# Splitting q and k transposed by a DMA instead of TensorE, and projecting q and k two batches ahead

## The chip, the cores and the metric

The kernel runs on one core of a Trainium2 chip. TensorE (PE) multiplies matrices out of SBUF into PSUM and can transpose 128x128 blocks against an identity matrix; VectorE (DVE), ScalarE (ACT) and GpSimd (POOL) work element by element; SyncE (SP) issues DMAs in the order of its program. The engines run side by side, each in its own program order, and wait for each other through semaphores. The metric is the device time of one execution in microseconds (us), the median over runs; lower is better.

## The reference

The model is an audio tower: a tokenizer (a convolution over the wave and a projection), then latent attention, then a mixture of experts. What matters here is the attention of the middle part, for 16 batches of 128 tokens with 16 heads of width 16:

```python
q = jnp.concatenate([q_c, _apply_rope(q_e, cos, sin)], axis=-1)
k = jnp.concatenate([k_c, _apply_rope(k_e, cos, sin)], axis=-1)
scores = jnp.einsum('bhqd,bhkd->bhqk', q, k) * scale
scores = jnp.where(causal[None, None], scores, -jnp.inf)
att = jax.nn.softmax(scores, axis=-1)
y = jnp.einsum('bhqk,bhkd->bhqd', att, v)
h = h + y.transpose(0, 2, 1, 3).reshape(b, t, c) @ Wc
```

The input of the attention is the layer norm of h; q, k and v are linear in it. After it the second layer norm, a router that picks the 512 best tokens of each of 8 experts, and the experts' two matrix products follow. They are not touched by the change.

## The kernel before

**Number format.** For accuracy close to float32 each operand of a large product is split into a high and a low float16 part, and three products are added (high times high, high times low, low times high). For the scores this is done inside one contraction: `parts` holds, for each token (partition) and each of the 32 q and k heads, a slot of 64 float16 numbers with the high and low parts of the 16 channels side by side. The whole tile is 128x2048 float16, 512 KB. The scores need q and k with the channels on the partitions, so `parts` must be transposed: 16 blocks of 128x128, two heads to a block, 8 blocks of q into `qT` and 8 of k into `kT`.

**Attention as a software pipeline.** Each engine runs `step(b, p)` once for each batch b from 0 to 15 (steps 2 and on in a loop of two steps, the last ones written out). p is the parity of b, which picks one of two buffers. Step b holds three batches' work:

- *the body*, batch b: `scores_for_max` (L514, scores with queries on the partitions, in two halves of 8 heads, in the PSUM tiles `ring[0]` and `ring[1]`), `row_max` on DVE (L813), `split_max` and `max_t` (the maxima transposed), `save_mT` on ACT, `scores_t` (L529, scores again, keys on the partitions, less the maxima), and three exponentials on ACT: `exp_high` (L1230) and `exp(b, 0)` of the first half, `exp(b, 1)` of the second (L1236).
- *the front*, batch n = b + 1: `xhat_t` (the normalised input transposed), `high_xT` and `low_xT` (its split), the projections `qk` (L484) and `v` (L489), `save_qk` and `rope`, `high_q` and `split_qk` (L783, which fill `parts`), `high_v` and `low_v`, then `qk_t` (L493), which transposes the 16 blocks on TensorE into the PSUM banks `front` and `qk_ps`, and `save_qkT` on DVE (L799) and `save_kT` on ACT (L1217), which copy them to `qT` and `kT`.
- *the tail*, batch o = b - 1: `high_p` (L807, DVE) and `low_p` (POOL), which split the exponentials, `values`, `divide`, `yn_t`, `save_ynT` (ACT), `out_proj` (L561) and `add_attention` (L841).

`norm1(b + 2)` normalises the input of the batch after. There is one `parts` tile, so `split_qk` and `high_q` of a batch wait until the transpose of the batch before has read it.

**Queues.** ACT's order within a step is `high_xT`, `save_qk`, `save_mT`, `high_v`, `high_q`, `exp_high`, `exp(b, 0)`, `save_ynT`, `save_kT`, `exp(b, 1)`. DVE's is `high_p`, `low_xT`, `row_max` twice, `split_max`, `rope`, `divide`, `split_qk`, `low_v`, `norm1`, `stats`, `save_qkT`, `add_attention`. SP issues the loads of the weights at the start, then the first expert's weights, then one store of 128 rows of the result after each step.

## Time and profile before

| what | value |
|---|---|
| median of 3 runs | 470.28 us (469.56 to 471.12) |
| the profiled execution's own time | 471.62 us |
| its span | 469.8 us |
| PE busy | 386.1 us (82%) |
| DVE busy | 347.8 us (74%) |
| ACT busy | 238.0 us (51%) |
| POOL busy | 209.0 us (44%) |
| mean granted TensorE clock | 0.892 of 2.4 GHz |
| DMA packets | 22318, 36.95 MB |

The page divides the span into 40 slices of 11.7 us:

```profile
## 2 busy tenths in 40 slices
PE   5986998999999999757223139999999999999993
PEld 3443665666665666436222024858585857676662
DVE  1888788888888888767899644868686868666641
ACT  2735555666655566413300017574849394939440
POOL 2203543334444334409910051658484838480613
PEclk9988899999999999855555558999999999999998
DMA  8950000000000000000050520272736364554413
```

Each digit is the busy share of a slice in tenths. The tokenizer and the weights of the projections fill the first three slices, the 16 steps of the attention the slices 4 to 17, the router and the choice of tokens those up to 23, the experts the rest. A share of busy time does not say which engine ends a step: on a chain of waits through several engines none of them need be busy all the time. PEclk is the clock that TensorE was granted, and the DMA row shows that the 16 DMA engines are all but idle in the attention.

### The profile page before, as it was taken

To read this page: it belongs to the slowest core of one execution; us is meant where nothing else is said; L and a number is where in the kernel's file an instruction comes from. 1 tells how busy PE (TensorE), PEld (TensorE's weight loads), DVE (VectorE), ACT (ScalarE), POOL (GpSimd) and SP (SyncE) were. 2 spreads that over 40 slices of the span, in tenths; PEclk is the share of its full clock that TensorE was granted. 3 is DMA by queue.
4 is the path that set the end of the run, shared out by engine and by line. 5 is a ranking of instruction groups with operands and counts; after the bars stand their busy time and mean duration, and the time that the engine had idled before them with its cause. 6 is when DMAs were issued, how large, how long until landed. Compare 5 with 4: busy or idle time off the path is not lost. (4 is left out here: it accounts for less than half of the span.)

```text
span 469.8 us, 11188 instructions
## 1 busy us (share of the span) xinstructions
PE 386.1 (82%) x4188; PEld 255.6 (54%) x4188; DVE 347.8 (74%) x788; ACT 238.0 (51%) x381; POOL 209.0 (44%) x159
## 2 busy tenths in 40 slices
PE   5986998999999999757223139999999999999993
PEld 3443665666665666436222024858585857676662
DVE  1888788888888888767899644868686868666641
ACT  2735555666655566413300017574849394939440
POOL 2203543334444334409910051658484838480613
PEclk9988899999999999855555558999999999999998
DMA  8950000000000000000050520272736364554413
GB/s 261 335 182 1 15 13 13 11 11 11 11 22 11 11 11 13 13 22 2 0 186 0 179 70 24 53 217 59 213 66 206 85 194 120 155 144 113 45 12 34
DMA packets 22318, 36.95 MB, mean 79 GB/s; under 512 B 1841, under 2 KB 18226, under 8 KB 21682
## 3 DMA queue, kind: packets, MB, share of 16 engines
q1 hardware_dynamic: 16146, 28.05, 17.8%
q0 software_dynamic: 6144, 8.52, 10.1%
q8 instruction: 18, 0.29, 0.2%
q14 instruction: 10, 0.08, 0.1%
HBM read 28.11 MB, written 8.45 MB: 78 GB/s over the span
## 5 line engine op out<-in xcount | busy, mean ns | idle before, releaser
L372 POOL TENSOR_TENSOR ph<-pT,ph 128x1024 f16<-128x1024 f32 x31 | 66.0, 2130 | 109.3 <-ACT pT L1239 96.8
L688 PE MATMUL ring<-kT,wh 128*128 128x512 f16 x384 | 87.9, 388 | 1.4 <-DVE kT L1146 1.4
L1392 POOL DMA_INDIRECT out<-parts,token_of x32 | 69.1, 2159 | 34.4 <-DVE parts L1162 29.9
L1385 POOL DMA_INDIRECT got<-token_rows,token_of x32 | 39.6, 1237 | 84.2 <-issue 39.4
L1350 ACT ACTIVATE xwin<-ring,b1e 128x512 f16<-128x512 f32 x64 | 44.0, 687 | 58.1 <-PE ring L688 56.8
L1151 DVE TENSOR_TENSOR xwin<-pT,xwin 128x512 f16<-128x512 f32 x64 | 44.1, 691 | 39.4 <-ACT pT L1355 39.3
L688 PEld LDWEIGHTS ring<-kT,wh 128*128 128x128 f16 x384 | 37.6, 99 | 46.1 <-issue 3.6
L1355 ACT ACTIVATE pT<-ring,b1e 128x512 f32<-128x512 f32 x64 | 43.5, 679 | 0.0
L707 PE MATMUL ring<-wh,xwin 128*128 128x256 f16 x384 | 43.2, 273 | 0.0
L707 PEld LDWEIGHTS ring<-wh,xwin 128*128 128x128 f16 x384 | 37.5, 98 | 4.4
L818 DVE TENSOR_REDUCE front<-ring 128x8 f32<-128x1024 f32 x32 | 37.7, 1225 | 0.2 <-issue 0.2
L1239 ACT ACTIVATE pT<-ring,lift 128x1024 f32<-128x1024 f32 x32 | 36.0, 1126 | 0.0
L895 DVE SCALAR_TENSOR_TENSOR wh<-stage,wh 128x1024 f16<-128x1024 f32 x28 | 34.0, 1215 | 0.0
L1259 ACT ACTIVATE wh<-stage 128x1024 f16<-128x1024 f32 x32 | 31.2, 1068 | 0.0
L1192 ACT ACTIVATE kT<-v_ps 128x512 f16<-128x512 f32 x8 | 4.8, 597 | 49.6 <-PE v_ps L676 49.6
L652 PE MATMUL front<-reach,ones_bf 128*128 128x56 bf16 x160 | 10.9, 229 | 22.9 <-DVE reach L1056 22.9
L481 PE MATMUL qk_ps<-wqkv,xT 128*128 128x512 f16 x96 | 25.8, 410 | 0.6 <-DVE wqkv L757 0.6
L549 PE MATMUL tail<-vv,ph 128*128 128x17 f16 x256 | 22.7, 173 | 4.0 <-DVE resid L843 2.5
L1203 ACT ACTIVATE qk<-qk_ps 128x256 f32<-128x256 f32 x16 | 6.1, 383 | 38.9 <-PE qk_ps L481 38.9
L549 PEld LDWEIGHTS tail<-vv,ph 128*128 128x128 f16 x256 | 20.1, 96 | 8.1 <-issue 6.5
L707 PE MATMUL front<-wh,xwin 128*128 128x256 f16 x192 | 22.6, 273 | 1.7 <-issue 0.7
L564 PE MATMUL tail<-later,ynT 128*128 128x256 f32 x64 | 18.9, 420 | 4.5 <-ACT ynT L1192 4.5
(216 smaller groups left out, 843.7 us busy)
## 6 DMA issues: line engine op xcount, KB each, us to landing
stage<-in_w SPq DMA_DIRECT2D x16, 1024.0 KB, 6.2
stage<-in_wd SPq DMA_DIRECT2D x3, 1024.0 KB, 11.3
token_rows<-rows SPq DMA_DIRECT2D x1, 2112.0 KB, 8.2
out<-resid SPq DMA_DIRECT2D x16, 128.0 KB, 1.7
b<-in_b SPq DMA_DIRECT2D x1, 1024.0 KB, 18.8
later<-in_later SPq DMA_DIRECT2D x1, 777.0 KB, 15.8
xwin<-in_xwin SPq DMA_DIRECT2D x2, 384.0 KB, 8.9
early<-in_early SPq DMA_DIRECT2D x1, 644.0 KB, 13.2
```

What stands on the lines that cost most here:

```text
L372: e.tensor_tensor(ph[:, 1, h, :], pT[:, h, :], ph[:, 0, h, :], ALU.subtract).then_inc(p_lo[half], 1)
L549: mm(o, ph[:, 0, n, :], vv[p][:, 0, h, :], start=True, stop=False)
L688: x = mm(o, W1[p][i][:, k, f * P:(f + 1) * P], gT[j][:, k, :], start=n == 0, stop=n == len(split_terms) - 1)
L707: x = mm(o, hid[i][:, f, t * P:(t + 1) * P], W2[p][j][:, f, :], start=n == 0, stop=n == len(terms) - 1)
L818: ve.tensor_reduce(negmax[:, 8 * half:8 * half + 8], ring[half][:, :].rearrange("q (h k) -> q h k", h=8), AX.X, ALU.max, negate=True).then ...
L895: x = ve.scalar_tensor_tensor(lo, src, WSCALE, hi, ALU.mult, ALU.subtract)
L1151: tt(hid[1][:, f, :], relu[:, f % 4, :], hid[0][:, f, :], ALU.subtract).then_inc(hid_lo, 1)
L1239: sc.activation(flat(pT[:, 8 * half:8 * half + 8, :]), ring[half][:, :], ACT.Exp, bias=lift[:, :]).then_inc(exp_done[half], 1)
L1350: sc.activation(hid[0][:, f, :], h1, ACT.Relu, bias=bias, scale=1.0 / WSCALE).then_inc(hid_hi, 1)
L1355: sc.activation(relu[:, f % 4, :], h1, ACT.Relu, bias=bias, scale=1.0 / WSCALE).then_inc(relu_done, 1)
L1385: gp.indirect_dma_start(got[p][:, t, :], None, table, bass.IndirectOffsetOnAxis(ap=token_of[:, e, t:t + 1], axis=0)).then_inc(got_in, 16)
L1392: gp.indirect_dma_start(out_rows, bass.IndirectOffsetOnAxis(ap=token_of[:, e, t:t + 1], axis=0), contrib[:, t, :], None, compute_op=ALU.ad ...
```

## The change

`qk_t`, `save_qkT` and `save_kT` are gone. SP issues one DMA for each batch, `transpose_parts`, that reads `parts` (128x2048 float16) and writes its 16 transposed blocks straight into SBUF, into `qkT[p]`, of which `qT[p]` and `kT[p]` are now the two halves. It waits for `parts_ready` and `q_lo` (the batch has been split) and for `T_ready[1]` of batch n - 2 (the last read of the buffer that it overwrites). `split_qk` and `high_q` of the next batch now wait for this DMA to have landed (`qkT_in`), and so does `scores_for_max` of its own batch.

The front of step b is now batch b + 2 for everything up to `parts`, and batch b + 1 for v alone (`v`, `high_v`, `low_v`); `norm1` is of batch b + 3. `xT` therefore has two buffers. The first two batches' q and k are made ahead of step 0, and the last two steps have no front. The wait for the roots of the later batches' variances (`first_root`) moves from step 2 to step 1. The stores of the result, a loop before, are written out and stand between the transposes in SP's queue, store n - 4 ahead of transpose n; the load of the first expert's weights stands behind the transpose of batch 1.

```diff
 def build(nc, a, out, table):
-        ident_h = sb("ident_h", [P, P], F16)
...
-        xT = sb("xT", [P, 2, CT, P], F16)
+        xT = [sb(f"xT{i}", [P, 2, CT, P], F16) for i in range(2)]
...
-        qT = [sb(f"qT{i}", [P, HP, P], F16) for i in range(2)]
-        kT = [sb(f"kT{i}", [P, HP, P], F16) for i in range(2)]
+        qkT = [sb(f"qkT{i}", [P, 2 * HP, P], F16) for i in range(2)]
+        qT = [t[:, 0:HP, :] for t in qkT]
+        kT = [t[:, HP:, :] for t in qkT]
...
-        qkT_ready = sem("qkT_ready")
-        kT_saved = sem("kT_saved")
-        qT_saved = sem("qT_saved")
+        qkT_in = sem("qkT_in")
...
         def _(sp):
-            sp.wait_ge(wd_lo, 24 // WCHUNK)
-            sp.dma_start(w1s, a["w1"][0].rearrange("(k p) f -> p k f", p=P)).then_inc(w1_in, 16)
-            sp.dma_start(w2s, a["w2"][0].rearrange("(f p) c -> p f c", p=P)).then_inc(w2_in, 16)
-            with sp.Fori(0, NB) as b:
+
+            def transpose_parts(n, p):
+                sp.wait_ge(parts_ready, at(n, 1))
+                sp.wait_ge(q_lo, at(n, 1))
+                sp.wait_ge(T_ready[1], at(n, -1))
+                sp.dma_start_transpose(qkT[p][:, :, :], flat(parts[:, :, :])).then_inc(qkT_in, 16)
+
+            def store_rows(b):
...
         def _(sp):
-                sp.dma_start(out_rows[bass.ds(b * P, P), :], resid[:, bass.ds(b, 1), :]).then_inc(resid_out, 16)
+                sp.dma_start(out_rows[b * P:(b + 1) * P, :], resid[:, b, :]).then_inc(resid_out, 16)
+
+            for n in range(4):
+                transpose_parts(n, n % 2)
+                if n == 1:
+                    sp.wait_ge(wd_lo, 24 // WCHUNK)
+                    sp.dma_start(w1s, a["w1"][0].rearrange("(k p) f -> p k f", p=P)).then_inc(w1_in, 16)
+                    sp.dma_start(w2s, a["w2"][0].rearrange("(f p) c -> p f c", p=P)).then_inc(w2_in, 16)
+            for n in range(4, NB):
+                store_rows(n - 4)
+                transpose_parts(n, n % 2)
+            for b in range(NB - 4, NB):
+                store_rows(b)
...
             def xhat_t(b):
-                pe.wait_ge(qT_saved, 2 * b)
+                pe.wait_ge(xT_lo, b)
+                pe.wait_ge(mT_saved, at(b, -2))
...
-            def project(o, b, cols):
+            def project(o, b, p, cols):
...
-                    x = mm(o, xT[:, i, k, :], wqkv[:, j, k, cols], start=n == 0, stop=n == len(split_terms) - 1)
+                    x = mm(o, xT[p][:, i, k, :], wqkv[:, j, k, cols], start=n == 0, stop=n == len(split_terms) - 1)
...
-            def qk(b):
+            def qk(b, p):
...
-                pe.wait_ge(kT_saved, 2 * b)
-                project(qk_ps[:, :], b, slice(0, 2 * C)).then_inc(qk_ready, 1)
+                pe.wait_ge(rope_done, b)
+                project(qk_ps[:, :], b, p, slice(0, 2 * C)).then_inc(qk_ready, 1)
...
-            def v(b):
+            def v(b, p):
...
         def _(pe):
-                project(v_ps[:, 0:C], b, slice(2 * C, 3 * C)).then_inc(v_ready, 1)
-
-            def qk_t(b):
-                pe.wait_ge(parts_ready, at(b, 1))
-                pe.wait_ge(q_lo, at(b, 1))
-                split = flat(parts[:, :, :])
-                for bank, first in ((front, 0), (qk_ps, HP)):
-                    o = bank[:, :].bitcast(F16)
-                    for i in range(HP):
-                        x = tr(o[:, i * P:(i + 1) * P], split[:, (first + i) * P:(first + i + 1) * P], ident_h[:, :])
-                x.then_inc(qkT_ready, 1)
+                project(v_ps[:, 0:C], b, p, slice(2 * C, 3 * C)).then_inc(v_ready, 1)
...
             def scores_for_max(b, p, half):
-                pe.wait_ge(kT_saved, at(2 * b, half + 1))
-                pe.wait_ge(qT_saved, at(2 * b, half + 1))
+                pe.wait_ge(qkT_in, at(16 * b, 16))
...
-            def step(b, p, has_front=True, has_tail=True, has_conv=False):
-                n, o = at(b, 1), at(b, -1)
+            def step(b, p, has_front=True, has_v=True, has_tail=True, has_conv=False):
+                n, o = at(b, 2), at(b, -1)
...
-                    qk(n)
-                if has_front:
-                    v(n)
+                    qk(n, p)
+                if has_v:
+                    v(at(b, 1), 1 - p)
...
-                if has_front:
-                    qk_t(n)
-                if has_tail:
...
         def _(pe):
-            qk(0)
+            qk(0, 0)
...
-            pe.wait_ge(bf_ready, 1)
-            qk_t(0)
+            xhat_t(1)
+            qk(1, 1)
...
-            v(0)
+            v(0, 0)
...
+            pe.wait_ge(bf_ready, 1)
...
-            with pe.Fori(2, NB - 3, 2) as b:
+            with pe.Fori(2, NB - 5, 2) as b:
...
-            step(NB - 2, 0)
-            step(NB - 1, 1, has_front=False)
+            step(NB - 4, 0)
+            step(NB - 3, 1)
+            step(NB - 2, 0, has_front=False)
+            step(NB - 1, 1, has_front=False, has_v=False)
...
-            def low_xT(b):
+            def low_xT(b, p):
...
-                tt(flat(xT[:, 1, :, :]), front[:, 0:C], flat(xT[:, 0, :, :]), ALU.subtract).then_inc(xT_lo, 1)
+                tt(flat(xT[p][:, 1, :, :]), front[:, 0:C], flat(xT[p][:, 0, :, :]), ALU.subtract).then_inc(xT_lo, 1)
...
             def split_qk(b):
-                ve.wait_ge(qkT_ready, b)
+                ve.wait_ge(qkT_in, 16 * b)
...
-            def save_qkT(b, p):
-                ve.wait_ge(qkT_ready, at(b, 1))
-                ve.wait_ge(T_ready[1], at(b, -1))
-
-                for i in range(0, HP, HP // 2):
-                    pairs, cols = slice(i, i + HP // 2), slice(i * P // 2, (i + HP // 2) * P // 2)
-                    cp(flat(qT[p][:, pairs, :]), front[:, cols].bitcast(F16)).then_inc(qT_saved, 1)
-
...
             def row_max(b, half):
-                    ve.wait_ge(qT_saved, at(2 * b, 2))
+                    ve.wait_ge(xT_lo, min(b + 3, NB) if isinstance(b, int) else b + 3)
...
-            def step(b, p, has_front=True, has_tail=True, has_next=True, has_stats=True, has_conv=False,
+            def step(b, p, has_front=True, has_v=True, has_tail=True, has_next=True, has_stats=True, has_conv=False,
...
-                n, o = at(b, 1), at(b, -1)
+                n, o = at(b, 2), at(b, -1)
...
-                    low_xT(n)
+                    low_xT(n, p)
...
-                    low_v(n, 1 - p)
+                if has_v:
+                    low_v(at(b, 1), 1 - p)
...
-                    norm1(at(b, 2))
+                    norm1(at(b, 3))
...
-                if not has_front:
+                if not has_v:
...
-                if has_front:
-                    save_qkT(n, 1 - p)
...
         def _(ve):
-            low_xT(0)
+            low_xT(0, 0)
+            norm1(1)
...
+            low_xT(1, 1)
+            norm1(2)
...
-            save_qkT(0, 0)
-            low_v(0, 0)
-            norm1(1)
+            rope(1)
...
+            low_v(0, 0)
+            split_qk(1)
...
-            step(1, 1, has_stats=False)
-            step(2, 0, has_root=True)
-            step(3, 1)
-            with ve.Fori(4, NB - 3, 2) as b:
+            step(1, 1, has_stats=False, has_root=True)
+            with ve.Fori(2, NB - 5, 2) as b:
...
-            step(NB - 2, 0, has_next=False)
-            step(NB - 1, 1, has_front=False, has_next=False)
+            step(NB - 4, 0)
+            step(NB - 3, 1, has_next=False)
+            step(NB - 2, 0, has_front=False, has_next=False)
+            step(NB - 1, 1, has_front=False, has_v=False, has_next=False)
...
-            def high_xT(b):
+            def high_xT(b, p):
...
-                sc.wait_ge(v_ready, b)
-                copy(flat(xT[:, 0, :, :]), front[:, 0:C]).then_inc(xT_hi, 1)
+                sc.wait_ge(v_ready, at(b, -1))
+                copy(flat(xT[p][:, 0, :, :]), front[:, 0:C]).then_inc(xT_hi, 1)
...
             def high_q(b):
-                sc.wait_ge(qkT_ready, b)
+                sc.wait_ge(qkT_in, 16 * b)
...
-            def save_kT(b, p):
-                sc.wait_ge(qkT_ready, at(b, 1))
-                sc.wait_ge(T_ready[1], at(b, -1))
-
-                for i in range(0, HP, HP // 2):
-                    pairs, cols = slice(i, i + HP // 2), slice(i * P // 2, (i + HP // 2) * P // 2)
-                    copy(flat(kT[p][:, pairs, :]), qk_ps[:, cols].bitcast(F16)).then_inc(kT_saved, 1)
-
...
-            def step(b, p, has_front=True, has_tail=True, has_conv=False):
-                n, o = at(b, 1), at(b, -1)
-                if has_front:
-                    high_xT(n)
+            def step(b, p, has_front=True, has_v=True, has_tail=True, has_conv=False):
+                n, o = at(b, 2), at(b, -1)
...
+                    high_xT(n, p)
...
+                if has_v:
+                    high_v(at(b, 1), 1 - p)
...
-                    high_v(n, 1 - p)
...
-                if has_front:
-                    save_kT(n, 1 - p)
...
         def _(sc):
-            high_xT(0)
+            high_xT(0, 0)
...
-            save_kT(0, 0)
+            high_xT(1, 1)
+            save_qk(1)
...
+            high_q(1)
...
-            with sc.Fori(2, NB - 3, 2) as b:
+            with sc.Fori(2, NB - 5, 2) as b:
...
-            step(NB - 2, 0)
-            step(NB - 1, 1, has_front=False)
+            step(NB - 4, 0)
+            step(NB - 3, 1)
+            step(NB - 2, 0, has_front=False)
+            step(NB - 1, 1, has_front=False, has_v=False)
...
         def _(gp):
-            gp.tensor_copy(ident_h[:, :], ident)
```

Three places in the order of the instructions. ACT's step in the loop, before (an even step; `parts` is `high_q`, `ph` is `exp_high`, the two `pT` are the other exponentials, `kT` is `save_kT`):

```order
L1192 ACTIVATE xT<-front 128x256
L1203 ACTIVATE qk<-qk_ps 128x32x8
L1192 ACTIVATE mT<-front 128x128
L1192 ACTIVATE vv<-v_ps 128x16x16
L1192 ACTIVATE parts<-qk 128x32x16
L1233 ACTIVATE ph<-ring,lift 128x1024
L1239 ACTIVATE pT<-ring,lift 128x1024
L1244 REGISTER_ALU
L1192 ACTIVATE ynT<-tail 128x256
L1192 ACTIVATE kT<-qk_ps 128x512 x2
L1239 ACTIVATE pT<-ring,lift 128x1024
```

and the same step of the changed kernel:

```order
L1190 ACTIVATE xT<-front 128x256
L1199 REGISTER_ALU
L1201 ACTIVATE qk<-qk_ps 128x32x8
L1190 ACTIVATE mT<-front 128x128
L1190 ACTIVATE vv<-v_ps 128x16x16
L1211 REGISTER_ALU
L1190 ACTIVATE parts<-qk 128x32x16
L1223 ACTIVATE ph<-ring,lift 128x1024
L1229 ACTIVATE pT<-ring,lift 128x1024
L1234 REGISTER_ALU
L1190 ACTIVATE ynT<-tail 128x256
L1229 ACTIVATE pT<-ring,lift 128x1024
```

The two copies of `kT` between the exponentials are gone; `xT`, `qk` and `parts` belong to a batch one later than before, `vv` to the same as before.

TensorE from the second scores of one step to the first scores of the next, in the loop, before (`mT,pick` subtracts the maxima, `mask_kq` masks, `early,yn` is `yn_t`, `later,ynT` is `out_proj`):

```order
L537 MATMUL ring<-qT,kT 128x128 x8
L537 MATMUL ring<-mT,pick 128x128 x8
L509 MATMUL ring<-mask_kq,ident_bf 64x512 x4
L558 MATMUL tail<-early,yn 128x128 x2
L500 MATMUL front<-ident_h,parts 128x128 x8
L500 MATMUL qk_ps<-ident_h,parts 128x128 x8
L564 MATMUL tail<-later,ynT 128x256 x2
L516 REGISTER_ALU
L521 MATMUL ring<-kT,qT 128x128 x8
L509 MATMUL ring<-mask_qk,ident_bf 64x512 x4
```

and in the changed kernel:

```order
L541 MATMUL ring<-qkT 128x128 x8
L541 MATMUL ring<-mT,pick 128x128 x8
L514 MATMUL ring<-mask_kq,ident_bf 64x512 x4
L562 MATMUL tail<-early,yn 128x128 x2
L568 MATMUL tail<-later,ynT 128x256 x2
L521 ISA
L525 MATMUL ring<-qkT 128x128 x8
L514 MATMUL ring<-mask_qk,ident_bf 64x512 x4
```

The 16 transposes between `yn_t` and `out_proj` are gone, and nothing has taken their place.

SP's queue in the changed kernel, from the last load of the start on (`stage<-in_w` is the first expert's weights):

```order
L383 DMA later<-in_later 128x1554
L383 DMA b<-in_b 128x2048
L402 DMA_TRANSPOSE qkT<-parts 128x16x128 x2
L412 DMA stage<-in_w 128x2x1024
L413 DMA stage<-in_w 128x8x256
L402 DMA_TRANSPOSE qkT<-parts 128x16x128 x2
L406 DMA out<-resid 128x256
L402 DMA_TRANSPOSE qkT<-parts 128x16x128
L406 DMA out<-resid 128x256
L402 DMA_TRANSPOSE qkT<-parts 128x16x128
```

Before, the two loads of `stage` came straight behind `b`, and behind them the 16 stores. Each transpose is one DMA instruction.

## Rows read from the trace of the kernel before

**Rows 1.** Stretches between `row_max` starts: busy by engine (instructions), PE clock, DMA, GB/s.

```profile
34.08:46.59 12.51, 8.73 (x97) 4.66 (x95) 10.48 (x37) 6.53 (x12) 3.77 (x2) 0.88 0.00 1
46.59:58.15 11.56, 11.24 (x161) 6.97 (x158) 8.45 (x22) 6.26 (x11) 5.85 (x17) 0.83 0.04 14
58.15:180.48 122.33, 114.17 (x1794) 74.98 (x1791) 104.85 (x265) 75.15 (x132) 51.06 (x25) 1.00 0.04 13
180.48:190.21 9.73, 8.88 (x146) 5.83 (x142) 8.00 (x22) 5.88 (x10) 4.04 (x2) 1.00 0.03 9
190.21:271.45 81.24, 33.95 (x459) 25.40 (x455) 65.10 (x183) 12.93 (x19) 31.55 (x34) 0.54 0.18 60
```

**Rows 2.** DVE timeline, step 8's end: start, us, engine, line, operation, count [idle before].

```profile
124.85 0.42 DVE L792 TENSOR_TENSOR parts<-qk,parts 128x256 f16<-128x256 f32 x1
...
126.43 0.76 DVE L805 COPY qT<-front 128x512 f16<-128x512 f16 x2
127.96 0.42 DVE L843 TENSOR_TENSOR resid<-tail,resid 128x256 f32 x1 [0.78 <-PE tail L564]
128.64 0.69 DVE L811 CAST ph<-pT 128x1024 f16<-128x1024 f32 x1 [0.25 <-ACT pT L1239]
129.30 0.42 DVE L762 TENSOR_TENSOR xT<-front,xT 128x256 f16<-128x256 f32 x1
129.64 1.22 DVE L818 TENSOR_REDUCE front<-ring 128x8 f32<-128x1024 f32 x1
```

**Rows 3.** ACT timeline of the same step.

```profile
123.67 0.63 ACT L1192 ACTIVATE parts<-qk 128x512 f16<-128x512 f32 x1
124.23 1.11 ACT L1233 ACTIVATE ph<-ring,lift 128x1024 f16<-128x1024 f32 x1
...
126.24 0.38 ACT L1192 ACTIVATE ynT<-tail 128x256 f32<-128x256 f32 x1
126.50 1.09 ACT L1192 ACTIVATE kT<-qk_ps 128x512 f16<-128x512 f16 x2
127.46 1.15 ACT L1239 ACTIVATE pT<-ring,lift 128x1024 f32<-128x1024 f32 x1
```

**Rows 4.** TensorE timeline, the end of the same step.

```profile
125.32 0.62 PE L500 MATMUL front<-ident_h,parts 128*128 128x128 f16 x8
125.78 0.61 PE L500 MATMUL qk_ps<-ident_h,parts 128*128 128x128 f16 x8
126.68 1.13 PE L564 MATMUL tail<-later,ynT 128*128 128x256 f32 x4 [0.28 <-ACT ynT L1192]
127.74 0.40 PE L521 MATMUL ring<-kT,qT 64*128 64x128 f16 x8
```

**Rows 5.** DMA queue of SP, and issues: count, KB of each, median us to landing.

```profile
q1 hardware_dynamic: 16146, 28.05, 17.8%
...
token_rows<-rows SPq DMA_DIRECT2D x1, 2112.0 KB, 8.2
out<-resid SPq DMA_DIRECT2D x16, 128.0 KB, 1.7
...
rows<-in_front_w SPq DMA_DIRECT2D x1, 512.0 KB, 3.7
```

**Rows 6.** Timeline of the start: DVE (batch 0 split, first `row_max`, `norm1` in step 1).

```profile
28.51 0.42 DVE L792 TENSOR_TENSOR parts<-qk,parts 128x256 f16<-128x256 f32 x1
...
34.08 2.36 DVE L818 TENSOR_REDUCE front<-ring 128x8 f32<-128x1024 f32 x2
...
53.91 0.41 DVE L765 TENSOR_SCALAR xhat<-resid,mv,rstd 128x256 f32<-128x256 f32 x1
```

**Rows 7.** The same start: TensorE, step 1's first scores and projection.

```profile
44.00 0.61 PE L521 MATMUL ring<-kT,qT 64*128 64x128 f16 x8 [3.04 <-DVE qT L805]
...
47.51 2.72 PE L481 MATMUL qk_ps<-wqkv,xT 128*128 128x512 f16 x6
```

**Rows 8.** The same start: the last operation of the roots on POOL.

```profile
50.95 0.21 POOL L364 TENSOR_TENSOR rstd<-rstd,newton 128x12 f32<-128x12 f32 x1
```

More of the change, by code:

```diff
@@ L612, in _ @@
             pe.wait_ge(eff_saved, 2)
-            qk(0)
+            qk(0, 0)
             effective(2)
             conv(6)
+            xhat_t(1)
+            qk(1, 1)
+            pe.wait_ge(eff_saved, 3)
+            v(0, 0)
+            pe.wait_ge(h_saved, PAIRS - 1)
             pe.wait_ge(bf_ready, 1)
-            qk_t(0)
-            pe.wait_ge(eff_saved, 3)
-            v(0)
-            pe.wait_ge(h_saved, PAIRS - 1)
             pe.wait_ge(pick_ready, 1)
@@ L961, in _ @@
             low_eff(2)
+            low_xT(1, 1)
+            norm1(2)
             conv_stats(2)
-            save_qkT(0, 0)
+            rope(1)
+            conv_stats(3)
             low_v(0, 0)
-            norm1(1)
-            conv_stats(3)
+            split_qk(1)
             conv_stats(4)
```

## The prediction

> **What bounds the kernel now.** I read the windows first [rows 1]. The changed code lies in the 16 steps of the attention, between the first `row_max` at 34.08 us and about 200 us; the stretch from 190.21 to the experts at 271.45 holds none of it, and starts when the attention ends, so what the attention gains or loses goes to the end of the span one for one. From step 2 to step 14 there are 12 steps in 122.33 us: 10.19 us a step. TensorE is busy for 114.17 of them and DVE for 104.85, ACT and POOL far less, and TensorE's clock is at its upper level (1.00). No engine is full, so a chain through several engines sets the step.
>
> The timelines of one step show that chain [rows 2 to 4]. ACT runs without a gap from `high_q` (123.67) over `exp_high` (124.23), the exponential of heads 0 to 7, the `ynT` copy (126.24), the two `kT` copies (126.50, 1.09 us) to the last exponential, 127.46 to 128.61. DVE's `high_p` waits 0.25 us for just that and starts at 128.64; `low_xT` follows, and the next step's `row_max` starts at 129.64. A second chain runs beside it and is nearly as late: `ynT` at 126.24, `out_proj` at 126.68 (it waits 0.28 us for `ynT`), `add_attention` at 127.96, for which DVE waits 0.78 us. `high_p` could start as soon as that is under way for 0.34 us, at 128.30.
>
> **The removed work.** TensorE loses 16 transposes a step (0.62 and 0.61 us, from 125.32 to about 126.4 [rows 4]). They stand in a gap: `out_proj` behind them waits for ACT anyway. Worth nothing by themselves. DVE loses the `qT` copies, 0.76 us from 126.43; behind them DVE waits for TensorE until 127.96, so this wait grows to 1.5 us: nothing. ACT loses the `kT` copies, and here the last exponential moves up by 0.96 us (127.46 less 126.50) and ends at about 127.65. What is late next is the second chain: `high_p` at 128.30 in place of 128.64. The gain is 0.34 us a step, not the 0.76 to 1.23 us that any one engine sheds. `low_xT` needs `xT`'s high part; the scores that precede its transposes on TensorE no longer wait for `kT` (they start behind `out_proj`, some 0.3 us earlier than 127.74), so it keeps pace. Period: 10.19 - 0.34 = 9.85 us. Over the 12 steps to step 14 that is 4.1 us, and 0.35 us more in step 14.
>
> **The added DMA.** No row shows a DMA that transposes. Let D be its time from issue to landing. It moves 512 KB in pieces of 256 bytes, 2048 of them. From below: a load of 512 KB lands after 3.7 us, a store of 128 KB after 1.7 us [rows 5]. By pieces: the table's store, 16x128 = 2048 rows of 1056 bytes, lands after 8.2 us. From above: SP's queue moved 16146 packets in 17.8% of 16 engines' 469.8 us, 0.083 us each; 2048 of them on 16 engines are 128 x 0.083 = 10.6 us. I take 5.5 us: pieces a quarter as long as the table's rows should fall nearer to the load of the same size; both ends stay for the range.
>
> The Trainium skill (DMA: Bandwidth & Descriptors, Latency and other measured facts) gives 261 GB/s for one measured DMA transpose, and about 2 us fixed for a DMA; an estimate from it is 2.0 + 2.0 = 4.0 us, below my value and with the same sum. No run here shows it yet.
>
> **Where D is hidden, and to which length.** Transpose n is issued at the end of step n - 2 (about 125.3: `parts` ends at 124.85 + 0.42 [rows 2]) and its own scores come more than a step later. But `parts` is one tile: `high_q` of the next batch waits for the landing, and it comes 9.85 - 1.6 = 8.2 us after the issue. Behind `high_q` on ACT stands `exp_high`, which is on the chain; behind `split_qk` on DVE stand `low_v`, `norm1` and `add_attention`. While D is under about 8.2 us nobody waits in a steady step. Above it the transposes form a chain of their own: landing, `high_q` and `split_qk` (123.67 to 125.27, 1.6 us), issue (0.1), D again: D + 1.7 us a batch.
>
> **The start.** Transpose 0 is issued at about 29.2 us (`parts` of batch 0 ends at 28.93 [rows 6]; one more `norm1` ahead of it costs 0.3 us). With D = 5.5 it lands at 34.7, batch 1 is split at 36.3, then statistics (0.7) and `low_xT`: first `row_max` at 37.3 in place of 34.08, 3.2 us late. Step 0 gives most of it back. It took 12.51 us with DVE busy for 10.48 [rows 1], because TensorE waited 3.04 us for the `qT` copy before step 1's scores [rows 7]; that wait is gone, and DVE's 10.48 less 0.76 plus 0.5 us between instructions is 10.2 us: step 1 starts at 47.5, 0.9 us late. Step 1 took 11.56 us at clock 0.83, against 10.19 at 1.00, its projection 2.72 us long. With less idle time on TensorE before it I count half of these 1.37 us as recovered. Step 2 starts within 0.3 us of 58.15; I take no difference. The new wait for the roots in step 1: POOL ended them at 51.16 [rows 8] and will end some 3 us later, at 54.1; `norm1` comes 7.3 us into the step (53.91 less 46.59), at 54.8. No wait, by 0.7 us. The first expert's weights go into the queue ahead of transpose 2 and land within about 7 us, by 43, when that transpose is issued.
>
> **Sum.** 0 at the start, -4.1, -0.35, and nothing in step 15, where no `kT` copy stood: -4.5 us. The profiled execution took 471.62 us, so 467.1; it lies 1.3 us above the median of 470.28. On the median: 465.8, predicted 466. The case's own range is 463.5 (all of step 1's 1.37 us, an earlier `low_xT`) to 468.5 (a late start, roots that wait).
>
> **Rivals.**
> *The start eats the gain.* With D between 6.5 and 8.1 us steady steps are free, but the first two splits wait. At 7.5: transpose 1 lands at 45.9, `exp_high` of step 0 follows 0.56 us later and step 1 starts 5.06 us after that, at 51.5; step 2 at 61.4, 3.2 us late; sum 3.2 - 4.45: 469 us.
> *No gain.* The chain through `out_proj` may be tighter than read, or a transfer beside the copies slow them; then steps stay at 10.19 and the start costs up to 1: 470.3 to 471.3 us. For it: only 0.34 us separates the two chains.
> *The transpose is too long (slower).* Mechanism: the reuse of `parts`. Transpose n lands at 29.2 + n(D + 1.7) + D. Step 13 holds the last front, behind transpose 14; step 14's `row_max` starts 5.6 us after its landing: 29.2 + 14(D + 1.7) + D + 5.6 = 58.6 + 15D. Before it was 180.48. So it decides from D = 8.1 us, and each us above costs 15. At the table's 8.2: 181.6, 471 us. At 10.6: 217.6, less 0.35, so 507 us. For it: small pieces, and 8.2 is right at the limit. Against it: a quarter of the bytes.
> *Block after block (slower).* If each of the 16 blocks goes like a DMA of its own, at 1.7 us each as the smallest repeated DMA here, D = 27.2 and step 14 starts at 467: 757 us. Against it: one instruction, no reason in a row for serial work. The Trainium skill (VectorE: DVE Perf Modes, The three transpose paths) puts one 128x128 block at 1309 ns by DMA against 390 ns on TensorE; an estimate from it for 16 in a row is 20.9 us, 662 us in all. It is the page that speaks against this change; no run here shows it yet.
> *The clock (slower).* TensorE was busy for 93% of the steady stretch; without the transposes it is (9.51 - 1.1) / 9.85 = 85%. If its clock fell as in step 1, a step would take 1.37 us more: 12 x (1.37 - 0.34) = +12.4, 483 us. Against it: step 14 with 8.88 of 9.73 busy kept 1.00 [rows 1].
>
> **Chances and range.** Forecast 0.47, start eats the gain 0.12, no gain 0.08, transpose too long 0.19, block after block 0.07, clock 0.07. What a measurement of this kernel can tell from no change is about 0.3%, 1.4 us. Faster by more: 0.47 and half of the second case, 0.53. Within: 0.06 + 0.08 = 0.14. Slower: 0.33. The range goes from 463 to 507, the upper bound of D by copying; outside lie block after block and a little of the rest, under 0.15. The likeliest case's own range stands above.
>
> **What would show it.** In the changed profile: landings of the DMA from `parts` to `qkT` near 5.5 us, and under 8; `row_max` starts 9.85 us apart; ACT's `high_q` waits for DVE's rope and not for a DMA; DVE waits about 1.5 us for `out_proj` ahead of `add_attention`; first `row_max` near 37.3, step 2 near 58; PE clock 1.00 to the end of step 14. I am wrong if `high_q` or `split_qk` wait for the DMA in every step, or if steps shorten by clearly more or less than 0.34 us.

## The result, and the profile after

The changed kernel takes 472.1 us (470.89 to 473.72, 17 runs), the kernel before beside it on the same chip 470.28 us (468.92 to 471.69, 17 runs). The ratio is 1.0043, with a 95% interval of 1.003 to 1.0056: slower by about 0.4%, where the forecast was 1% faster. The time lies inside the forecast's wide range (463 to 507), but on the other side of no change and outside the range given for the likeliest case (463.5 to 468.5). The profiled execution took 472.48 us (before 471.62).

The windows view of the changed kernel, the stretches that answer to [rows 1], with the same columns (busy by engine, PE clock, DMA share, GB/s). The last three are steps 1, 2 to 13 and 14:

```profile
36.47:47.49 11.02, 9.17 (x106) 4.61 (x107) 9.97 (x34) 5.45 (x10) 2.51 (x2) 0.81 1.06 285
47.49:57.92 10.43, 8.62 (x128) 5.21 (x127) 8.01 (x19) 5.30 (x9) 7.79 (x17) 0.96 0.32 65
57.92:182.00 124.08, 101.19 (x1582) 63.24 (x1579) 97.12 (x239) 63.55 (x107) 50.44 (x24) 1.00 0.31 63
182.00:192.27 10.27, 7.95 (x130) 5.26 (x126) 5.38 (x12) 4.07 (x6) 4.26 (x2) 0.83 0.05 14
```

The work went away as planned: in the steady stretch PE is busy for 101.19 us in place of 114.17, DVE for 97.12 in place of 104.85, ACT for 63.55 in place of 75.15 [rows 1]. Yet the stretch is 1.75 us longer (124.08 against 122.33).

Where the difference arises, read from the starts of `row_max` in the DVE timelines of both kernels:

| part | before, us | after, us | difference |
|---|---|---|---|
| start of step 0 | 34.08 | 36.47 | +2.39 |
| steps 0 and 1 | 12.51, 11.56 | 11.02, 10.43 | -2.62 |
| steps 2 to 12 (11 steps) | 112.22 (10.20 each) | 114.50 (10.41 each) | +2.28 |
| step 13 | 10.11 | 9.58 | -0.53 |
| step 14 | 9.73 | 10.27 | +0.54 |
| start of step 15 | 190.21 | 192.27 | +2.06 |

The start, which I feared, costs nothing in the end: step 2 begins 0.23 us earlier than before, which is less than two profiles of the same engine work differ (step 2 of e3 below, whose engines do what those of the kernel before do, begins at 57.76). The steady steps are where the forecast failed: they should have become 0.34 us shorter and became 0.21 us longer. At the end of the span +0.9 of the +2.06 us is left in the two profiled executions (470.7 against 469.8) and 1.8 in the medians. The work behind the start of step 15 is the same in every kernel here (but for the dummy of e6), and yet takes 279.6 us in the profile before, 278.4 in the one after, and 277.8 to 279.3 in those of e1 to e6; why it spreads is open.

Step 13 is shorter because step 14 has no front any more: `low_xT` no longer stands between `high_p` and `row_max`. DVE at the start of step 13 and of step 14, changed kernel:

```profile
170.74 0.98 DVE L807 CAST ph<-pT 128x1024 f16<-128x1024 f32 x1
171.86 0.42 DVE L766 TENSOR_TENSOR xT<-front,xT 128x256 f16<-128x256 f32 x1
172.42 2.36 DVE L814 TENSOR_REDUCE front<-ring 128x8 f32<-128x1024 f32 x2
...
181.09 0.98 DVE L807 CAST ph<-pT 128x1024 f16<-128x1024 f32 x1
182.00 2.35 DVE L814 TENSOR_REDUCE front<-ring 128x8 f32<-128x1024 f32 x2
```

From `high_p` to `row_max` it is 1.68 us with `low_xT` (and the wait for it, see e1) and 0.91 without. In the kernel before this happens only once, at the start of step 15.

The DVE timeline of the changed kernel, end of step 8, which answers to [rows 2] (start, us, engine, line, operation, count, idle before):

```profile
128.94 0.42 DVE L839 TENSOR_TENSOR resid<-tail,resid 128x256 f32 x1 [1.69 <-PE tail L568]
129.29 0.87 DVE L807 CAST ph<-pT 128x1024 f16<-128x1024 f32 x1
130.28 0.42 DVE L766 TENSOR_TENSOR xT<-front,xT 128x256 f16<-128x256 f32 x1
130.84 2.36 DVE L814 TENSOR_REDUCE front<-ring 128x8 f32<-128x1024 f32 x2
```

ACT of the same step ([rows 3] before):

```profile
127.23 0.38 ACT L1190 ACTIVATE ynT<-tail 128x256 f32<-128x256 f32 x1
127.49 1.12 ACT L1229 ACTIVATE pT<-ring,lift 128x1024 f32<-128x1024 f32 x1
129.87 0.38 ACT L1190 ACTIVATE xT<-front 128x256 f16<-128x256 f32 x1 [1.25 <-PE front L486]
```

and TensorE ([rows 4] before):

```profile
127.66 1.13 PE L568 MATMUL tail<-later,ynT 128*128 128x256 f32 x4 [1.27 <-ACT ynT L1190]
128.72 0.40 PE L525 MATMUL ring<-qkT 64*128 64x128 f16 x8
...
129.39 0.44 PE L486 MATMUL front<-early,xhat 128*128 128x128 f32 x2
```

Several things can be read here. The wait of `high_p` for ACT is gone; it starts right behind `add_attention`, as forecast, but takes 0.87 us in place of 0.69. This is the end of the first of the loop's two steps. At the end of the second `high_p` takes 0.69 us, but starts 0.58 us behind the start of `add_attention` in place of 0.34, with no wait that the profile shows:

```profile
139.32 0.42 DVE L839 TENSOR_TENSOR resid<-tail,resid 128x256 f32 x1 [1.69 <-PE tail L568]
139.90 0.69 DVE L807 CAST ph<-pT 128x1024 f16<-128x1024 f32 x1
```

Either way part of the gain is gone. `low_xT` starts no earlier: a chain of `out_proj` (127.66), the first scores (128.72), the mask, the two transposes of `xhat` (129.39), ACT's `high_xT` (129.87) holds it until 130.28. And `row_max` starts 0.56 us behind `low_xT`, before 0.34.

Measured from the start of the step's own `row_max` (119.51 before, 120.46 after), the places where the two kernels could differ:

| operation | before | after |
|---|---|---|
| `ynT` copy on ACT | 6.73 | 6.77 |
| `out_proj` | 7.17 | 7.20 |
| first scores of the next step | 8.23 | 8.26 |
| transposes of `xhat` | 8.90 | 8.93 |
| `high_p` | 9.13 | 8.83 |
| `low_xT` | 9.79 | 9.82 |
| `row_max` of the next step | 10.13 | 10.38 |

The row that the prediction leaves out stands in ACT's timeline of the kernel before. First TensorE's two transposes of `xhat`, then the copy that waits for them:

```profile
128.41 0.44 PE L471 MATMUL front<-early,xhat 128*128 128x128 f32 x2
128.88 0.38 ACT L1192 ACTIVATE xT<-front 128x256 f16<-128x256 f32 x1 [0.28 <-PE front L471]
```

The copy ends at 129.26, and `low_xT` started at 129.30, just where `high_p` made way for it. Two chains ended there within 0.04 us of each other, and the change cut one of them.

The DMA of the changed kernel: the new transposes with the median time from issue to landing in us, and the shortest, median and longest of the 16 landings:

```profile
qkT<-parts SPq DMA_TRANSPOSE x16, 4.3
...
DMA to landing us min/median/max: 4.2/4.3/5.2
```

D is 4.3 us, and never over 5.2. In the steady steps nothing waits for it.

### The profile page after: what moved, and what is told of

It is laid out like the page before. It is cut to its first block and busy times, and to the rows that moved or that the text cites. A ratio compares the mean times of both kernels' runs of the same rounds, so it can differ in the third digit from the quotient of the medians.

```text
span 470.7 us, 10483 instructions
## 1 busy us (share of the span) xinstructions
PE 370.8 (79%) x3932; PEld 241.1 (51%) x3932; DVE 339.3 (72%) x756; ACT 223.2 (47%) x349; POOL 209.0 (44%) x158
## 2 busy tenths in 40 slices
DMA packets 55601, 45.38 MB, mean 96 GB/s; under 512 B 35121, under 2 KB 51506, under 8 KB 54962
## 5 line engine op out<-in xcount | busy, mean ns | idle before, releaser
L692 PE MATMUL ring<-qkT,wh 128*128 128x512 f16 x384 | 87.7, 387 | 1.4 <-DVE qkT L1144 1.4
L692 PEld LDWEIGHTS ring<-qkT,wh 128*128 128x128 f16 x384 | 37.6, 99 | 45.9 <-issue 3.3
L1190 ACT ACTIVATE qkT<-v_ps 128x512 f16<-128x512 f32 x8 | 4.8, 598 | 49.6 <-PE v_ps L680 49.6
L839 DVE TENSOR_TENSOR resid<-tail,resid 128x256 f32 (+1 forms) x16 | 6.8, 424 | 28.1 <-PE tail L568 28.0
```

What stands on the lines that cost most here:

```text
L692: x = mm(o, W1[p][i][:, k, f * P:(f + 1) * P], gT[j][:, k, :], start=n == 0, stop=n == len(split_terms) - 1)
```

## The experiments

In the edits `a` stands for the changed kernel as the base, `b` for the kernel before. Two theories stood at the beginning. *The own wait*: `row_max` in the changed kernel waits for `xT_lo`, a semaphore that DVE's own `low_xT` just ahead of it raises, so DVE can't begin one instruction before the other has ended. *The traffic*: 33,283 more packets (55601 against 22318) slow the copies and casts in SBUF.

### e1: the own wait taken out (base a)

`row_max` writes into the bank `front` that `low_xT` has read; DVE's program order already puts the one behind the other.

```diff
                     ve.wait_ge(mst_ready, b)
-                    ve.wait_ge(xT_lo, min(b + 3, NB) if isinstance(b, int) else b + 3)
                 ve.tensor_reduce(negmax[:, 8 * half:8 * half + 8],
```

> The changed kernel without the wait of row_max on xT_lo, its own engine's semaphore. Theory A (the own wait costs): in the changed profile row_max starts 0.56 us after low_xT, before it started 0.34 us after it; without the wait 0.34 us again, so 0.22 us less in each of 14 steps, 3.1 us: steps of 10.12 us, 469.0 us in all. Theory B (the DMA traffic of the transposes slows the engines or the copies, and the wait only sits beside it): no change, 472.1 us.

Measured: 468.99 us (468.16 to 472.9, 12 runs) beside 470.89; ratio 0.9973, 0.9953 to 0.9993. DVE's timeline of it, the same place:

```profile
126.95 0.87 DVE L807 CAST ph<-pT 128x1024 f16<-128x1024 f32 x1
127.95 0.42 DVE L766 TENSOR_TENSOR xT<-front,xT 128x256 f16<-128x256 f32 x1
128.29 2.35 DVE L813 TENSOR_REDUCE front<-ring 128x8 f32<-128x1024 f32 x2
```

`row_max` is 0.34 us behind `low_xT` again and the steps take 10.16 and 10.24 us in turn, where the kernel before has 10.13 and 10.25; over steps 2 to 12 that is 10.19 against 10.20. So one wait turns the change from a small gain (0.3%) into a loss. The 0.34 us a step that I had forecast is still not there: of the 2.09 us by which this profile is ahead of the one before at the start of step 15, 1.22 lie before step 2 and 0.70 in steps 13 and 14.

### e2: the same wait put into the kernel before (base b)

```diff
                     ve.wait_ge(qT_saved, at(2 * b, 2))
+                    ve.wait_ge(xT_lo, min(b + 2, NB) if isinstance(b, int) else b + 2)
                 ve.tensor_reduce(negmax[:, 8 * half:8 * half + 8],
```

> The kernel before with the one wait added: row_max waits until low_xT of the same step has ended (xT_lo). Theory A: row_max starts 0.56 us behind low_xT in place of 0.34, 15 steps x 0.22 = 3.3 us more, 473.6 us. Theory B: no change, 470.3 us.

Measured: 473.48 us (8 runs), ratio 1.0066, 1.0039 to 1.0092. DVE:

```profile
131.18 0.42 DVE L762 TENSOR_TENSOR xT<-front,xT 128x256 f16<-128x256 f32 x1
131.71 2.36 DVE L819 TENSOR_REDUCE front<-ring 128x8 f32<-128x1024 f32 x2
```

The distance is 0.53 us in place of 0.34, and the steps take 10.31 and 10.48 us. With no DMA in play the same wait costs the same: the theory holds from both sides.

### e3: the DMA transposes alone (base b)

The kernel before, unchanged in its work, with 16 more DMA transposes of a constant tile (a part of the projections' weights, 128x2048 float16) into a tile that nobody reads, one in each step, issued where the changed kernel issues its own in a steady step (5.60 us behind the start of `row_max`, there 5.78).

```diff
+            for b in range(NB):
+                sp.wait_ge(T_ready[1], b + 1)
...
+                sp.dma_start_transpose(dump[:, :, :], wqkv[:, :, :, :].rearrange("p i k c -> p (i k c)")[:, 0:16 * P]).then_inc(dumped, 16)
```

> The kernel before with a DMA transpose of the same size (128x2048 float16, SBUF to SBUF) in each step, issued at the same place (when the second scores are done), of a constant tile into a spare tile that nobody reads; nobody but SP waits for it. Theory A: traffic alone costs nothing, 470.3 us, no duration changes. Theory B: the traffic stretches copies and matmuls, 472 us or more, steps 0.15 us or more longer.

Measured: 470.57 us (12 runs), ratio 0.9997, 0.9977 to 1.0017; steps of 10.13 and 10.25 us. Its DMA view:

```profile
dump<-wqkv SPq DMA_TRANSPOSE x16, 3.6
```

SP's queue moves the same number of packets and bytes as in the changed kernel, and the steady stretch takes the same busy time on every engine (PE 104.67 us in steps 2 to 12 against 104.66, DVE 96.14 against 96.15, ACT 68.95 against 68.89). The traffic costs nothing that can be resolved here; that theory falls, and with it the "beside the copies" half of the rival *no gain*.

### e4: the transposes of `xhat` moved ahead of `out_proj` (base a, without the own wait)

This tests that the chain from `out_proj` to `low_xT` is what holds the step. `xhat_t` of the next step's front goes between `yn_t` and `out_proj`, into TensorE's idle time of 1.27 us.

```diff
-                if has_front:
-                    xhat_t(n)
                 scores_for_max(b, p, 1)
...
                     yn_t(o)
+                if has_next:
+                    xhat_t(at(b, 3))
+                if has_tail:
                     out_proj(o)
```

> The changed kernel without the own wait, and with the two transposes of xhat for the next step's front moved on TensorE from between the two first scores to the idle 1.27 us ahead of out_proj. Theory A2 (beside the own wait, low_xT is held by the chain out_proj, first scores, xhat's transposes, high_xT, which ends at 9.79 us of the step as before): the chain goes, low_xT follows high_p at about 9.6, row_max at 9.9; steps of 9.9 to 9.95 us, 12 x 0.2 less than e1: 466.5 us. If low_xT is held by high_p alone (0.87 us long beside POOL, in place of 0.69): as e1, 469.0 us.

Measured: 465.91 us (465.36 to 467.37, 6 runs), ratio 0.9896, 0.9871 to 0.992. Steps of 9.94 and 10.00 us. With the second chain out of the way, the first shows its gain, 0.23 us a step of the 0.34 (10.19 to 9.96 over steps 2 to 12).

### e5: `high_xT` and `low_xT` into the gaps too (base a, on top of e4)

On ACT `high_xT` goes ahead of `exp(b, 1)`, on DVE `low_xT` ahead of `add_attention`, where DVE idled for 1.69 us.

```diff
                     high_p(o)
-                if has_front:
-                    low_xT(n, p)
                 row_max(b, 0)
...
                     early_roots()
+                if has_next:
+                    low_xT(at(b, 3), 1 - p)
                 if has_tail:
...
                     save_ynT(o)
+                if has_next:
+                    high_xT(at(b, 3), 1 - p)
                 exp(b, 1)
```

> As e4 (no own wait, xhat's transposes ahead of out_proj), and both halves of the split of xT moved with them: high_xT on ACT ahead of the last exponential, low_xT on DVE into its 1.69 us wait ahead of add_attention. Theory A2: row_max then follows high_p directly, about 0.34 us earlier than in e4: steps of 9.6 us, 462 us. The last exponential ends 0.26 us later, at 8.55 us of the step, still ahead of add_attention's end. If the last exponential or the first scores hold row_max after all: steps stay at 9.9 to 10.0, 466 us.

Measured: 463.04 us (461.46 to 464.22, 6 runs) beside 470.72; ratio 0.9826, 0.9795 to 0.9856. DVE:

```profile
121.98 0.42 DVE L768 TENSOR_TENSOR xT<-front,xT 128x256 f16<-128x256 f32 x1 [0.66 <-ACT xT L1192]
123.01 0.42 DVE L840 TENSOR_TENSOR resid<-tail,resid 128x256 f32 x1 [0.60 <-PE tail L568]
123.35 0.87 DVE L809 CAST ph<-pT 128x1024 f16<-128x1024 f32 x1
124.14 2.35 DVE L815 TENSOR_REDUCE front<-ring 128x8 f32<-128x1024 f32 x2
```

Between `high_p` and `row_max` nothing stands any more; steps take 9.62 and 9.65 us, 0.34 less than in e4, which is the distance from `low_xT` to what follows it. This version beats both kernels.

### e6: a dummy projection in the last two steps (base a, on top of e5)

Step 14 of the changed kernel has no front and its clock is 0.83 in the profile (before 1.00 [rows 1]); in e5 it is 0.71, and the step takes 10.65 us. Here steps 14 and 15 project q and k once more, into a bank that nobody reads.

```diff
+                if not has_front:
+                    pe.wait_ge(rope_done, NB)
+                    for m, (i, j, k) in enumerate(split_terms):
+                        mm(qk_ps[:, :], xT[1][:, i, k, :], wqkv[:, j, k, 0:2 * C], start=m == 0, stop=m == len(split_terms) - 1)
```

> e5 with the projection of q and k computed once more, for nobody, in steps 14 and 15, which have no front. Theory C (the clock of TensorE falls in step 14 in many executions because the work of the front has moved two steps ahead: 0.83 and a step of 10.27 us in the changed profile, 1.00 and 9.57 in e1's): the clock stays at 1.00 and 0.5 us is gained in the median. If the clock does not matter there: no change against e5, or 0.3 us more for the added work.

Measured: 461.93 us (460.97 to 463.58, 6 runs), ratio 0.9814, 0.9785 to 0.9842. Step 14 of e5 and then of e6, windows:

```profile
172.16:182.81 10.65, 8.69 (x121) 5.38 (x119) 5.16 (x12) 4.18 (x6) 4.27 (x3) 0.71 0.04 14
```

```profile
172.35:181.91 9.56, 8.13 (x136) 5.11 (x132) 5.37 (x12) 4.06 (x6) 4.25 (x2) 1.00 0.06 17
```

With more work on TensorE the step is 1.09 us shorter, at clock 1.00. But this is one profile beside one, and the profile of e1, whose step 14 has neither a front nor the dummy, kept the clock too:

```profile
178.55:188.12 9.57, 6.84 (x130) 4.54 (x127) 5.39 (x13) 4.06 (x6) 4.25 (x2) 1.00 0.05 15
```

So did that of e9 (9.58 us at 1.00). Without a front the clock was below 1.00 in the profiles of the changed kernel, e4 and e7 (0.83), e5 and e10 (0.71) and e8 (0.74, where it was down to 0.78 in the step before already), and at 1.00 in e1 and e9; with a front or the dummy it was 1.00 in all four (before, e2, e3, e6). That the missing front lets the clock fall fits this, and it doesn't force it. What is shown is the price: the same step takes 9.57 us at 1.00 (e1) and 10.27 at 0.83. In the medians e6 is 1.1 us ahead of e5, but the intervals of the two overlap, so a gain of the whole kernel is not shown.

### e7 and e8: the transpose made two and three times as long (base a)

Ahead of each transpose SP issues one (e7) or two (e8) into a tile that nobody reads, and waits for the landing of each. That makes D about 8.6 and 13 us and tests the formula of the rival *the transpose is too long*.

```diff
+                for i in range(1):
+                    sp.dma_start_transpose(dump[:, :, :], flat(parts[:, :, :])).then_inc(dumped, 16)
+                    sp.wait_ge(dumped, 16 * (1 * n + i + 1))
                 sp.dma_start_transpose(qkT[p][:, :, :], flat(parts[:, :, :])).then_inc(qkT_in, 16)
```

> The changed kernel with each transpose behind a dummy of the same size of the same tile, whose landing SP waits for first: D of 8.7 us in place of 4.3. By the chain through the one parts tile (58.9 + 15 D for step 14's row_max, 0.3 later start than forecast): 189.4 us against 182.0, so 7.4 us more, 479.5 us, most of it in the first steps since D + 1.7 = 10.4 is just a step. If only the scores two steps later wait for the transpose: 472 to 474 us.

> As e7 with two dummies, D of 13.1 us. By the chain through parts: D + 1.7 = 14.8 us a step, row_max of step 14 at 58.9 + 15 x 13.1 = 255 us, 73 us more, 545 us. If only the scores wait: the transpose has more than a step, some 10 to 20 us more in all.

Measured for e7: 487.26 us (2 runs), ratio 1.0345, 1.0295 to 1.0395. The first three `row_max` of e7, DVE timeline:

```profile
40.73 2.36 DVE L819 TENSOR_REDUCE front<-ring 128x8 f32<-128x1024 f32 x2
55.00 2.36 DVE L819 TENSOR_REDUCE front<-ring 128x8 f32<-128x1024 f32 x2
70.55 1.23 DVE L819 TENSOR_REDUCE front<-ring 128x8 f32<-128x1024 f32 x1
```

From there on nearly all steps take 10.39 and 10.46 us, as in the changed kernel: 12.6 of the 13.1 us at step 14 are there at step 2 (70.55 against 57.92) and come from the first batches. A D of 8.6 is free in a steady step and dear at the start, where there is no work to hide it behind. I had expected step 14 at 189.4 and it began at 195.1: steps 0 and 1 took 14.27 and 15.55 us. Two waits at the start are not in the formula: the dummy of batch 2, which follows the load of the first expert's weights in SP's queue, landed 6.8 us after its issue in place of 4.3 (49.94 to 56.73), and TensorE waited 6.5 us for a transpose before the scores of the next batch.

Measured for e8: 546.5 us (1 run), step 14 at 256.27, expected 255. Its waits between 60 and 180 us (in total, times, longest):

```profile
ACT parts L1195 <- DMA qkT<-parts: 23.6, 8, 7.1
DVE parts L796 <- DMA qkT<-parts: 20.1, 8, 6.9
```

Both writers of `parts` wait for the landing in every step. The 255 is hit by two misses that cancel: by the formula step 2 starts at 77.5 and each step takes 14.8 us, measured are 83.63 and 14.39 on average. This is what the rival looks like when it is true; in the changed kernel no such row exists in the steady stretch.

### e9: ACT's copies back (base a, without the own wait)

Two copies of 128x512 from PSUM (float32 there, float16 in the tile, which nobody reads) where `save_kT` stood; the pair takes 1.09 us, as the `kT` copies did. If ACT's relief were worth anything in the step, e1 would be faster than this.

```diff
                     save_ynT(o)
+                if has_front:
+                    for i in range(0, HP, HP // 2):
+                        copy(flat(dump[:, i:i + HP // 2, :]), qk_ps[:, :])
                 exp(b, 1)
```

> e1 (the changed kernel without the own wait) with two copies of 128x512 from PSUM to a spare float16 tile put on ACT where the two kT copies stood, for nobody. Theory A2 (taking the copies off ACT bought nothing, since low_xT is held by out_proj, the first scores and xhat's transposes): steps stay at 10.16 to 10.24, 469 us. The reading of the prediction (the last exponential held the step, 0.34 us): steps of 10.5 us, 473 us.

Measured: 470.18 us (468.32 to 472.47, 12 runs) beside 471.09; ratio 0.9983, 0.9961 to 1.0005, which overlaps with that of e1. The steps are those of e1, 10.16 and 10.24 us. DVE:

```profile
127.68 0.69 DVE L808 CAST ph<-pT 128x1024 f16<-128x1024 f32 x1 [0.25 <-ACT pT L1229]
128.34 0.42 DVE L767 TENSOR_TENSOR xT<-front,xT 128x256 f16<-128x256 f32 x1
128.68 2.35 DVE L814 TENSOR_REDUCE front<-ring 128x8 f32<-128x1024 f32 x2
```

The picture of [rows 2] is back: the wait of 0.25 us, `high_p` later and shorter, `low_xT` and `row_max` at the same distance. The 1.1 us taken off ACT shorten no step by themselves. The 1.2 us between the medians of e9 and e1 are not resolved by their intervals.

### e10: `high_p` kept apart from POOL's `low_p` (base a, on top of e5)

Why is `high_p` longer? POOL's timeline of the changed kernel:

```profile
127.48 2.13 POOL L370 TENSOR_TENSOR ph<-pT,ph 128x1024 f16<-128x1024 f32 x1 [5.52 <-ACT pT L1229]
130.24 2.13 POOL L370 TENSOR_TENSOR ph<-pT,ph 128x1024 f16<-128x1024 f32 x1 [0.63 <-DVE ph L807]
```

`low_p` of the first half ends at 129.61, and `high_p` of the second, now earlier, begins at 129.29 beside it. In e10 `high_p` waits until it has ended.

```diff
                 ve.wait_ge(pv_done[1], b)
+                ve.wait_ge(p_lo[0], at(b, 1))
                 cp(ph[:, 0, H // 2:, :], pT[:, H // 2:, :]).then_inc(p_hi[1], 1)
```

> e5 with high_p on DVE held back until POOL's low_p of the first half of the same batch has ended. Theory P (high_p takes 0.87 to 0.98 us in the changed kernel in place of 0.69 because POOL's low_p runs beside it): 0.69 us in each step, while it starts about 0.7 us later; steps of 10.1 us, about 468 us. If something else stretches it (the DMA's writes, or its earlier place): it stays at 0.87 us.

Measured: 464.87 us (1 run); steps 9.89 and 9.85 us. The group of `high_p` between 58 and 160 us (count, busy us, mean ns, idle before), in e10:

```profile
L810 DVE CAST ph<-pT 128x1024 f16<-128x1024 f32 x10 | 6.9, 694 | 3.6 <-POOL ph L370 3.6
```

and in e5:

```profile
L809 DVE CAST ph<-pT 128x1024 f16<-128x1024 f32 x10 | 8.0, 801 | 0.6 <-issue 0.2
```

694 ns is its duration in the kernel before and in e9 too, where it also starts after `low_p`. The timelines of e5 say more than the mean: in every second step `high_p` runs 0.32 us beside `low_p` and takes 0.87, in the others at most 0.10 us beside it and takes 0.69. The DMA is out as the cause, for in e9 the transpose issued at 124.29 is in flight for 4.3 us, all through the `high_p` at 127.68 that takes 0.69. So the overlap with POOL's operation lengthens it, by 0.18 us where it is 0.32 long and by 0.11 on average; that is shown. Waiting costs more (0.36 us each) than it saves, though less than the 0.7 us that I had expected.

## Why the prediction was wrong, point by point

**D and where it is hidden: right.** 4.3 us against the 5.5 I took, inside the bounds (3.7 to 10.6). The Trainium skill (DMA: Bandwidth & Descriptors, Latency and other measured facts) led to an estimate of 4.0 us, nearer than my own value. The rival *block after block* is refuted: one instruction with 16 blocks took 4.3 us, not 27.2. The estimate from the Trainium skill (VectorE: DVE Perf Modes, The three transpose paths) was 20.9 us for 16 blocks in a row; the trace does not agree with it. *The transpose is too long* did not happen; e8 shows its mechanism for a D above the break-even (both writers of `parts` wait in every step), and e7 that near it the steady steps are free. For the start the formula is 6 us short in both.

**The start: right in its end, partly by luck.** Forecast: step 1 at 47.5 and step 2 near 58; measured 47.49 and 57.92. The first `row_max` came at 36.47 instead of 37.3, since D was 1.2 us shorter, and step 0 took 11.02 us, at clock 0.81, instead of 10.2: two misses of 0.8 us that cancel. The clock of these steps differs from profile to profile (0.88 and 0.83 before, 0.94 and 0.91 in e3 with the same engine work). No wait for the roots. The rival *the start eats the gain* is out.

**The removed work, the step that failed: "`low_xT` keeps pace".** I let the first scores start 0.3 us earlier since they no longer wait for `kT`. They had not waited for `kT` but for TensorE itself, busy with `out_proj` [rows 4: it starts at 126.68 and is 1.13 long, the scores follow at 127.74 without an idle time]. `out_proj` waits for `ynT` and moved by nothing. So `low_xT` stayed at 9.8 us into the step, and the 0.34 us, of which 0.30 do exist in the step shown (`high_p` starts that much earlier), end in front of it. This cost the forecast 12 x 0.34 = 4.1 us. e9 shows that the copies' removal alone is worth nothing in a steady step, e4 that the gain appears once the `xhat` transposes leave that chain: 9.97 us a step, where I had forecast 9.85. The missing 0.12 has, by e4's timeline, a different source in each of the loop's two steps: at the end of the first `high_p` takes 0.87 us in place of 0.69, at the end of the second it takes 0.69 but starts 0.58 us behind `add_attention` in place of 0.34. The prediction had neither; the second is read from the trace and not tested.

**The added wait, missed altogether: `xT_lo` in `row_max`.** The diff shows it, and it looks free because DVE has always passed `low_xT` by then. It isn't: the next instruction no longer starts while the last one ends. 10.41 less 10.20 is 0.21 us a step, 2.28 us over steps 2 to 12; e1 and e2 show it from both sides. Without it the change would have been a small gain (e1, 0.3%).

**The last steps: 0.35 us of step 14 wrong in sign.** I argued that step 14 had kept its clock. But in that step TensorE still had the front of batch 15, which the change moves up. DVE's row in step 14 of the changed kernel:

```profile
191.03 0.42 DVE L839 TENSOR_TENSOR resid<-tail,resid 128x256 f32<-128x256 f32 x1 [3.72 <-PE tail L568]
```

It waits 3.72 us for `out_proj`, in a step with the granted clock at 0.83: between the two levels, so lower for part of it. The step took 10.27 us against 9.73; at clock 1.00 it takes 9.57 (e1), so the clock makes the sign. Step 13, behind which no `low_xT` stands any more, gives the same back (-0.53), and the sum had no term for that. The rival *the clock* thus was real in one step of this profile, and wrong for the other twelve: at 101.19 busy of 124.08 us, 82%, the clock stayed at 1.00.

**The rival *no gain*** came nearest. Its reason was right ("the chain through `out_proj` may be tighter than read"); it put the time at 470.3 to 471.3 and lacked the wait.

**The sum as measured** up to the start of step 15: -0.23 at the start of step 2, +2.28, -0.53, +0.54: +2.06 us. Forecast: 0, -4.1 and -0.35.

## What to carry to other kernels

Where an instruction waits for two things, "what is late next" has to be followed back through all engines, as far as the first thing that the edit moves; a chain that ends within 0.04 us of the removed wait leaves nothing of the gain, and taking the waits out of the second chain (e4, e5: another 6 us) is what turned an idle relief into time. A wait on an engine's own last instruction is not free, so drop those that program order already gives, and read every added `wait` line of a diff as a cost. When work is moved ahead in a pipeline, look at the steps that it leaves: what no longer stands in them (step 13) and TensorE's clock (step 14).

## What the runs showed of the hardware

- One DMA transpose of 128x2048 float16 from SBUF to SBUF lands after 4.3 us (3.6 in e3, from a constant tile that only TensorE reads; which difference matters is not tested). Beside the engines' work it costs them nothing that these runs resolve: 470.57 us with 16 such DMAs, 470.89 without.
- A wait of DVE for the semaphore of its own last instruction costs 0.19 to 0.22 us: behind an operation of 0.42 us the next otherwise starts after 0.34 us, with the wait after 0.53 or 0.56 (e2 and the changed kernel).
- A DVE cast of 128x1024 from float32 to float16 takes 694 ns alone, and 0.87 us when POOL works on a tile of the same size during its first 0.32 us (e5, e10); with 0.44 us beside it, 0.98 (changed kernel, the cast at 181.09).
- TensorE's granted clock in step 14 without a front was 0.83 (changed kernel, 7.95 us of 10.27 busy) and 0.71 (e5, 8.69 of 10.65), but 1.00 in e1 (6.84 of 9.57), and 1.00 with the added projection (e6, 8.13 of 9.56). The busy time is itself longer at the lower clock, so these shares do not tell cause from effect, and what makes the clock fall in one profile and not in another stays open. The step costs 0.70 us more at 0.83 than at 1.00.
